# Fourth stage of a quantized separable convolution: pointwise results packed into three PSUM banks, and two banks in turn for one group of the depthwise convolution

**Profiler page.** How to read it: one execution, slowest core, us unless ns; L and a number is a source line. 1 busy time by engine, 2 the same in 40 slices (tenths; PEclk the granted TensorE clock), 3 DMA queues, 4 the chain that set the end, 5 groups by cost and what they waited for, 6 DMA issues and landing times.

```text
span 2736.9 us, 106712 instructions
## 1 busy us (share of the span) xinstructions
PE 1403.0 (51%) x48482; PEld 826.6 (30%) x48482; DVE 1949.8 (71%) x1471; ACT 1413.4 (52%) x995; POOL 101.8 (4%) x175
## 2 busy tenths in 40 slices
PE   0000048777777577777888888872322322322232
PEld 0000036555555322225555555551101100110010
DVE  8999969777786799977888888886444444444444
ACT  0000037666666488877888888873333333333332
POOL 0000011111110000000000000000000000000000
PEclk9999999999998799999999999996556565555655
DMA  9999979999999488876888888897999999999999
GB/s 395 425 425 425 425 322 413 427 408 405 408 404 399 174 287 289 287 265 179 246 246 248 246 245 249 247 296 305 430 430 429 429 430 430 429 430 429 430 429 403
DMA packets 147632, 972.75 MB, mean 355 GB/s; under 512 B 12944, under 2 KB 13200, under 8 KB 86928
## 3 DMA queue, kind: packets, MB, share of 16 engines
q1 hardware_dynamic: 126864, 745.85, 72.7%
q10 hardware_dynamic: 20736, 226.50, 19.6%
HBM read 670.31 MB, written 301.99 MB: 355 GB/s over the span
## 4 chain that ended last, share of the span: by engine, by line
DMA 53%; PE 21%; ACT 12%; DVE 7%; issue 6%; SPq 1%; DVEq 0%; ACTq 0%; POOL 0%
DMA arena<-x 26%; DMA arena<-ints 24%; PE psum L904 14%; ACT arena L735 8%; DVE arena L704 3%; PE psum L891 2%; DMA out<-arena 2%; DVE col L487 2%; PE psum L949 2%; ACT arena L787 2%; ACT arena L749 2%; PE psum L944 2%; PE psum L945 2%; DVE arena L577 0%; PE psum L915 0%
## 5 line engine op out<-in xcount | busy, mean ns | idle before, releaser
L915 PE MATMUL psum<-arena,pw_mat 128*128 128x384 f16 x1536 | 402.6, 403 | 652.1 <-DVE arena L620 553.9
L891 PE MATMUL psum<-arena,diag_pair 32*64 32x384 f16 x18432 | 432.2, 342 | 487.3 <-DVE arena L505 377.2
L735 ACT ACTIVATE arena<-psum 128x1536 int16<-128x1536 f32 (+1 forms) x384 | 492.3, 1289 | 256.1 <-PE psum L891 136.2
L847 ACT ACTIVATE arena<-psum,col 128x1536 f32<-128x1536 f32 x192 | 301.2, 1628 | 563.8 <-PE psum L915 503.6
L891 PEld LDWEIGHTS psum<-arena,diag_pair 32*64 32x64 f16 x18432 | 303.1, 110 | 616.2 <-issue 410.2
L904 PE MATMUL psum<-arena,diag 32*32 32x384 f16 x27648 | 367.5, 328 | 92.0 <-ACT arena L735 79.5
L915 PEld LDWEIGHTS psum<-arena,pw_mat 128*128 128x128 f16 x1536 | 144.7, 113 | 876.7 <-issue 708.8
L620 DVE TENSOR_SCALAR arena<-arena,col 128x6144 int16<-128x6144 int16 x48 | 90.2, 1880 | 440.5 <-DMA arena<-ints 440.5
L904 PEld LDWEIGHTS psum<-arena,diag 32*32 32x32 f16 x27648 | 302.4, 88 | 183.8 <-issue 163.5
L487 DVE TENSOR_REDUCE col<-arena 128x1 f32<-128x3072 f32 x96 | 321.8, 3353 | 29.6 <-DMA arena<-x 29.1
L704 DVE TENSOR_TENSOR arena<-arena 128x3072 f32<-128x3072 f32 x96 | 317.9, 3352 | 14.3 <-ACT arena L847 14.3
(11 more groups left out here) (81 smaller groups left out, 705.5 us busy)
## 6 DMA issues: line engine op xcount, KB each, us to landing
arena<-x SPq DMA_DIRECT2D x282, 1536.0 KB, 29.2
arena<-ints SPq DMA_DIRECT2D x144, 1536.0 KB, 10.8
out<-arena ACTq DMA_DIRECT2D x96, 1536.0 KB, 14.6
ints<-arena ACTq DMA_DIRECT2D x48, 1536.0 KB, 11.8
ints<-arena SPq DMA_DIRECT2D x192, 384.0 KB, 6.0
pww<-pw_w SPq DMA_DIRECT2D x1, 128.0 KB, 2.1
eye_sb<-eyes SPq DMA_DIRECT2D x1, 80.0 KB, 2.0
dwwq<-dw_q SPq DMA_DIRECT2D x1, 45.0 KB, 2.1
```

The source lines that it names most:

```text
L735: nc.scalar.activation(dst, psum[:, bank:bank + banks, 0:TE], ACT.Copy, scale=BITS_ONE).then_inc(evacuated, 1)
L847: nc.scalar.activation(dst, src, ACT.Relu, bias=obias, scale=oscale).then_inc(p5_relu, 1)
L891: last = nc.tensor.matmul(dst.rearrange("p (r w) -> p r w", w=W), diag_pair[i * QUAD:(i + 1) * QUAD, 3 * m + kw, :], four_apart(img1_f16, ...
L915: last = nc.tensor.matmul(psum[:, bank + j, 0:TE], pw_mat[:, v, :], src, start=True, stop=True)
```

**Timings so far.**

| what | before |
|---|---|
| median of 3 runs | 2732.5 us (2730.87 to 2737.52) |
| profiled execution, own time | 2738.66 us |
| profiled execution, span | 2736.9 us |
| granted TensorE clock, mean | 0.838 |
| busy share PE / DVE / ACT | 51% / 71% / 52% |
| busy share PE / DVE / ACT, 1700 to 1800 us (fourth stage) | 84% / 86% / 83% |
| granted clock, DMA share there | 1.00, 0.89 |

**Reference program.**

```python
def fake_quant(x, bits):
    qmax = float(2 ** (bits - 1) - 1)
    scale = jnp.maximum(jnp.max(jnp.abs(x)) / qmax, 1e-08)
    return jnp.clip(jnp.round(x / scale), -qmax - 1.0, qmax) * scale

y = qconv(x, w1, b1, groups=128, pad=1)   # depthwise 3x3
y = qconv(y, p1, pb1, groups=1, pad=0)    # pointwise 128x128
y = relu(y)
y = qconv(y, w2, b2, groups=128, pad=1)   # depthwise 3x3
y = qconv(y, p2, pb2, groups=1, pad=0)    # pointwise 128x128
return relu(y) + x
```

**Modification.** The pointwise result of a step, 1536 columns, goes into banks 0 to 2 (512 columns in each, three matmuls in place of four). The convolution uses banks 3, 4 and 5 for its first three groups, and bank 6 or 7, in turn, for the fourth. ScalarE evicts banks 3 and 4 in one instruction, then the fourth group in another with a semaphore of its own (`p4_evac_rest`), which the convolution waits for one step later; VectorE evicts bank 5. The quantization writes its codes in the order that the three matmuls read, the tile of a step in one run. The running maximum and the store wait for the new semaphore in place of ScalarE's first one.

```diff
-    ACT_BANKS = 3
+    PW_BANKS = 3
+    CONV_BANK = 3
+    ACT_BANKS = 2
+    PWE = NT * TE // PW_BANKS
...
-        HEAD4_EVAC = 1
+        HEAD4_EVAC = 2
...
             def store2(i, c):
-                sp.wait_ge(p4_evac_act, NSTEP * i + (SPC * c + SPC + HEAD4_EVAC))
                 sp.wait_ge(p4_evac_dve, NSTEP * i + (SPC * c + SPC + HEAD4_EVAC))
+                sp.wait_ge(p4_evac_rest, NSTEP * i + (SPC * c + SPC + HEAD4_EVAC))
...
-                nc.vector.tensor_scalar(half_int[h].rearrange("p (j n) -> p j n", j=NT), src, requant[:, 1:2], rbias1,
+                src = src.rearrange("p j (t n) -> p t j n", t=2)
+                nc.vector.tensor_scalar(half_int[h].rearrange("p (t j n) -> p t j n", t=2, j=NT), src, requant[:, 1:2], rbias1,
                                         ALU.mult, ALU.add).then_inc(p4_quant, 1)
...
-                dst = stage2[c % 3].rearrange("p (g t n) -> p g t n", g=NT, t=SPC)[:, ACT_BANKS:NT, t, :]
-                nc.vector.tensor_scalar(dst, psum[:, 4 + ACT_BANKS:8, 0:TE], BITS_ONE, None,
+                dst = stage2[c % 3].rearrange("p (g t n) -> p g t n", g=NT, t=SPC)[:, ACT_BANKS, t, :]
+                nc.vector.tensor_scalar(dst, psum[:, CONV_BANK + ACT_BANKS, 0:TE], BITS_ONE, None,
                                         ALU.mult).then_inc(p4_evac_dve, 1)
...
             def highest4(i, u, first=False):
-                dve.wait_ge(p4_evac_act, NSTEP * i + (2 * u + 2 + HEAD4_EVAC))
                 dve.wait_ge(p4_evac_dve, NSTEP * i + (2 * u + 2 + HEAD4_EVAC))
+                dve.wait_ge(p4_evac_rest, NSTEP * i + (2 * u + 2 + HEAD4_EVAC))
...
-                src = psum[:, 0:NT, 0:TE].rearrange("p j (g w) -> p j g w", w=W)
+                src = psum[:, 0:PW_BANKS, :].rearrange("p b n -> p (b n)").rearrange("p (j g w) -> p j g w", j=NT, w=W)
                 nc.scalar.activation(dst, src, ACT.Relu, bias=rbias2, scale=rscale2).then_inc(p4_relu, 1)
...
+            def evac4(i, k):
+                evac(i, k, CONV_BANK, ACT_BANKS, stage2, p4_conv, p4_stored, 64, p4_stats, 2, p4_evac_act)
+                c, t = divmod(k, SPC)
+                dst = stage2[c % 3].rearrange("p (g t n) -> p g t n", g=NT, t=SPC)[:, NT - 1, t, :]
+                nc.scalar.activation(dst, psum[:, 6 + k % 2, 0:TE], ACT.Copy, scale=BITS_ONE).then_inc(p4_evac_rest, 1)
...
-                    evac(i, k - LAG4, 4, ACT_BANKS, stage2, p4_conv, p4_stored, 64, p4_stats, 2, p4_evac_act)
+                    evac4(i, k - LAG4)
...
-                            dst = psum[j * QUAD:(j + 1) * QUAD, bank + i, 0:TE]
+                            bank = CONV_BANK + i + (k % 2 if i == NT - 1 else 0)
+                            dst = psum[j * QUAD:(j + 1) * QUAD, bank, 0:TE]
...
+            def pointwise4(codes, t):
+                for b in range(PW_BANKS):
+                    src = codes[:, (t * PW_BANKS + b) * PWE:(t * PW_BANKS + b + 1) * PWE]
+                    last = nc.tensor.matmul(psum[:, b, :], pw_mat[:, 0, :], src, start=True, stop=True)
+                return last
...
                 pe.wait_ge(p4_evac_act, PASS2 * n + (k + HEAD4_EVAC))
                 pe.wait_ge(p4_evac_dve, PASS2 * n + (k + HEAD4_EVAC))
+                pe.wait_ge(p4_evac_rest, PASS2 * n + (k - 1 + HEAD4_EVAC))
                 pe.sem_inc(conv_begun, 1)
-                depthwise(k, 4).then_inc(p4_conv, 1)
+                depthwise(k).then_inc(p4_conv, 1)
...
-                    pointwise(0, half_f16[k // 2], k % 2, 0).then_inc(p4_pw, 1)
+                    pointwise4(half_f16[k // 2], k % 2).then_inc(p4_pw, 1)
```

More of the change, by code:

```diff
@@ L58, in separable_convs @@
     NW = NCH * NWC
-    assert C == P and TE == 2 * W and TE <= 512 and NQ % XS == 0 and NCH % 3 == 0 and NWC * WE == HALF and BPP == 3 and PASS2 == SPC
+    assert C == P and TE == 2 * W and TE <= 512 and NQ % XS == 0 and NCH % 3 == 0 and NWC * WE == HALF and BPP == 3 and PASS2 == SPC and PWE == 512
     x_ch = x.rearrange("b c h w -> b c (h w)")
@@ L212, in separable_convs @@
         p4_evac_dve = sem("p4_evac_dve")
+        p4_evac_rest = sem("p4_evac_rest")
         p4_stats = sem("p4_stats")
@@ L805, in _ @@
             act.sem_inc(p4_evac_act, HEAD4_EVAC)
+            act.sem_inc(p4_evac_rest, HEAD4_EVAC)
             act.wait_ge(pool_filled, 2)
@@ L823, in act_step4 @@
                 if k >= LAG4:
-                    evac(i, k - LAG4, 4, ACT_BANKS, stage2, p4_conv, p4_stored, 64, p4_stats, 2, p4_evac_act)
+                    evac4(i, k - LAG4)
                 elif not first:
-                    evac(i - 1, k - LAG4 + NSTEP, 4, ACT_BANKS, stage2, p4_conv, p4_stored, 64, p4_stats, 2, p4_evac_act)
+                    evac4(i - 1, k - LAG4 + NSTEP)
             for k in range(NSTEP):
@@ L833, in _ @@
             for k in range(NSTEP - LAG4, NSTEP):
-                evac(NB - 1, k, 4, ACT_BANKS, stage2, p4_conv, p4_stored, 64, p4_stats, 2, p4_evac_act)
+                evac4(NB - 1, k)
             act.wait_ge(scale_ready, 3)
@@ L895, in depthwise_pairs, with depthwise @@
                 return last
-            def depthwise(k, bank):
+            def depthwise(k):
                 for tap in range(9):
@@ L908, in depthwise, with pointwise5 @@
                 return last
-            def pointwise(v, codes, t, bank):
-                run = codes.shape[1] // NT
+            def pointwise4(codes, t):
[3 more added lines that the diff above has]
+                return last
+            def pointwise5(codes, t, bank):
                 for j in range(NT):
-                    src = codes[:, j * run + t * TE:j * run + (t + 1) * TE]
-                    last = nc.tensor.matmul(psum[:, bank + j, 0:TE], pw_mat[:, v, :], src, start=True, stop=True)
+                    src = codes[:, j * RUN + t * TE:j * RUN + (t + 1) * TE]
+                    last = nc.tensor.matmul(psum[:, bank + j, 0:TE], pw_mat[:, 1, :], src, start=True, stop=True)
                 return last
@@ L985, in _ @@
             pe.wait_ge(p4_evac_dve, NS + HEAD4_EVAC)
+            pe.wait_ge(p4_evac_rest, NS + HEAD4_EVAC)
             with pe.Fori(0, NB) as i:
@@ L990, in _ @@
                     pe.wait_ge(p5_relu, NSTEP * i + (k + 1))
-                    pointwise(1, yring_f16[k // SPC % 3], k % SPC, 4 * (k % 2)).then_inc(p5_pw, 1)
+                    pointwise5(yring_f16[k // SPC % 3], k % SPC, 4 * (k % 2)).then_inc(p5_pw, 1)
 def kernel(x, L0_conv_w1, L0_conv_b1, L0_conv_p1, L0_conv_pb1, L0_conv_w2, L0_conv_b2, L0_conv_p2, L0_conv_pb2):
```

**Effect.** New time over old: 0.9865, so faster.

| what | before | after |
|---|---|---|
| median, us | 2733.81 (2730.87 to 2737.52, 4 runs) | 2697.56 (2692.56 to 2700.53, 4 runs) |
| ratio after to before | | 0.9865, 95% interval 0.9849 to 0.9881 |
| profiled execution, own time / span, us | 2738.66 / 2736.9 | 2692.56 / 2690.8 |
| busy share PE / DVE / ACT, 1700 to 1800 us | 84% / 86% / 83% | 88% / 90% / 92% |
| granted clock there | 1.00 | 1.00 |

The last row is the time from one ReLU to the ReLU 24 steps later, read off ScalarE's timeline; images two to seven agree with one another within 0.02 us. A step is 3.187 us before and 3.011 us after. The kernel got 36 us (1.35% by the ratio) faster.

The account below looks back on a forecast made before the run. The prediction took the convolution and three-bank eviction to bound the kernel before, and a loop through VectorE after: 192 times 0.16 us is 31 us, with rounding 32 us, giving 2700 us, range 2676 to 2720 us.

Parts of the forecast that it names:

- The step before: Fourth stage, 192 steps: 3.16 us a step read from the timeline, rounded up to 3.18 us for the gaps.
- The step after: Fourth stage: a step becomes 3.02 us, 0.16 us less in each of 192 steps.
- The loop that bound before: Fourth stage: the convolution and ScalarE's 1.13 us eviction of three banks, for which the next convolution waits, set the step.
- The new evictions: ScalarE in the fourth stage: at 0.84 ns an element, 0.81 us for two banks and 0.49 us for one.
- third instruction: ScalarE's split eviction: its own work grows to 2.93 us a step, about 2.8 us less overlap, below the step.
- The step said to bind next: VectorE's eviction, minimum, quantization, then TensorE's pointwise product and convolution: 6.07 us for two steps, about 6.0 with overlap.
- the loop of convolution and eviction alone: Fourth stage after the change, convolution and two-bank eviction: 0.02 + 0.81 + 0.12 + 1.90 = 2.85 us a step.
- The strongest way to slower: Quantization's new writing order runs at the minimum's rate, 1.75 instead of 1.07 us: about 2765 us; slower by over 0.3%: 0.09.

**Why the prediction was right.**

The main cause, shown: in the fourth stage the next convolution no longer waits for the whole eviction of the one before, only for two of the three banks that ScalarE empties. This took the step from 3.19 to 3.01 us, which in 192 steps is about 32 to 34 of the 36 us measured (2733.81 to 2697.56 us). It gave no more because another loop then set the step: VectorE's eviction, minimum and quantization, then the pointwise product and the convolution on TensorE, 6.02 us for two steps. With the packing alone the kernel took 2732.10 us, no change; with everything but the turn of the two banks (each convolution waiting for the fourth group of the step directly before) it took 2764.06 us.

Point by point, with the forecast of 2700 us, a range of 2676 to 2720 us, and 0.82 for faster:

- The step before was put at 3.18 us, 3.16 us rounded up for gaps; it was 3.187 us. The 3.16 us counted up to the end of a convolution at 1710.37 and not to the eviction that begins behind it, at 1710.47; with it these two steps take 6.41 us. The step after was put at 3.02 us and was 3.011 us. So the saving was 0.176 us a step where 0.16 was forecast, 33.8 us in 192 steps in place of 31.
- The loop that bound before was said to be convolution plus the 1.13 us eviction of three banks. Shown: the chain of the kernel before is made of these two, and exchanging two operations of VectorE there changed nothing (2735.15 against 2734.44 us).
- The new evictions were estimated from two older lengths at 0.81 us for two banks and 0.49 us for one. They took 810 and 486 ns. The Trainium skill, "ScalarE: Activation LUTs", section "What ACT_TABLE_LOAD costs", gives 186 ns plus 0.833 ns an element for an activation with constants, and some 93 ns of overlap from one to the next. By that, an estimate, they would be 826 and 506 ns; the traces lie 16 to 20 ns lower, and the second starts 0.70 us after the first, an overlap of 0.11 us.
- The splitting adds a third instruction to ScalarE's step and its busy share rose from 83% to 92%; it was said not to bind. Shown: with half of that third instruction left out (486 to 324 ns) the kernel took 2695.68 us, no change.
- The step said to bind next was the loop of VectorE's eviction, minimum, quantization, pointwise product and convolution, 6.07 us for two steps or about 6.0 with the overlap. The trace has 6.02 us, and the pointwise product waits for the quantization in it. The overlap at the border of product and convolution was there (0.07 us); three matmuls did not cost less than four (0.82 us both). Shown: with the minimum left out the kernel took 2678.75 us, 19 us less than the change. This term decided the number: with the loop of convolution and eviction alone (2.85 us a step) I would have forecast some 2670 us.
- The 2.85 us given for the loop of convolution and two-bank eviction was too short. With the minimum left out, where this loop sets the step, a step took 2.91 us: once in four steps the pointwise product starts 0.24 us late and the convolution behind it 0.11 us late, and in two more of the four a hand-over between the engines takes 0.20 us in place of 0.12 or 0.08 us in place of 0.02. It had no part in the sum, as the other loop was longer.
- The strongest way to slower, a quantization at the rate of the minimum, did not happen: 1074 ns before and after.
- Not forecast: the end of the stage, after its last ReLU, took 21.8 us before and 17.2 us after. Other kernels have 19.5 us (packing alone), 20.2 us (VectorE's two operations exchanged on the kernel before), 17.9 us (half of the third instruction left out) and 19.5 us (the same exchange after the change). In these stretches TensorE stands still in the middle of a convolution. One profile of each cannot say how much of the 4.7 us is the change's.

What stays open: how much the order of VectorE's operations costs after the change. Their amount alone does not fill the step: in 300 us VectorE stood 29.4 us ahead of the maximum, 0.59 us in each pair of steps, mostly for ScalarE's eviction of the fourth group. But with the quantization ahead of the minimum and all work kept, the kernel took 2691.87 us, 6 us less than the change and not the 17 us that the opened loop would give. The medians are too close to tell these 6 us from noise; the trace has 71.60 in place of 72.27 us for 24 steps, 5.4 us in all. One round in four was long there, 3.23 us: VectorE came late to its eviction in it, and the pointwise product started 0.24 us late. Which of the two costs the time was not separated.

**What to carry to other kernels.**

When a wait is taken off a loop, look for the next loop before multiplying the saving: add up, from the timeline, the path through each other engine and back, over as many steps as its schedule repeats (here two), and let the longest one set the number. A busy share does not name that loop: taking 0.16 us a step off ScalarE, busy for 92%, changed nothing, and taking 1.6 us in two steps off VectorE, busy for 90%, took 19 us off the kernel, since its minimum stands ahead of the quantization for which TensorE waits. A bank freed by packing brings nothing by itself (ratio 0.9994 with the packing alone); what brings time is the wait that it lets one drop. The Trainium skill says in "Perfetto Trace Analysis", section "Matmuls", to let independent groups rotate through PSUM banks, so that eviction overlaps the next group's matmuls. The traces here agree: with one group in turn over two banks, its eviction ran under the next convolution (1701.71 to 1702.20 us, the convolution from 1701.92) and a step went from 3.19 to 3.01 us.

**What the runs showed of the hardware.**

- Four matmuls of 384 columns and three of 512 take the same 0.82 us from the first start to the last end (1536 columns in both, at a granted clock of 1.00).
- TensorE can stop in the middle of one accumulation, with no semaphore between its matmuls, near the beginning and the end of the stage. Timeline of the kernel before, at the end:

```profile
1842.31 1.85 PE L904 MATMUL psum<-arena,diag 32*32 32x384 f16 x140 [1.27 <-ACT arena L735]
1849.93 0.51 PE L904 MATMUL psum<-arena,diag 32*32 32x384 f16 x4 [5.77 <-issue]
```

The 144 matmuls of this convolution are split into 140 and 4, with 5.77 us between them, while loads of x for the next stage are under way. Where the stops fall goes by the place in the program: the other kernel with the same TensorE code (VectorE's two operations exchanged on the kernel before) has the same split into 140 and 4, with 4.39 us between them. All four kernels with TensorE's code of the change split the last convolution into 1, 128 and 15, and the one with the packing alone into 3, 128 and 13. The length of a stop varies at the same place: the second of the last convolution took 3.14 us after the change, 1.49, 2.31 and 5.33 us in the three others. In the steady part of the stage there is no such stop: from 1500 to 1800 us all of TensorE's idle time ahead of its convolutions stands to the evictions, before and after. Late arrival of the program's code is a guess that fits: the stops lie 127 or 128 matmuls apart, and the queue that the profile calls `instruction` moved one packet from 1847 to 1850 us and one from 1850 to 1855 us in the kernel before. No run here tests it.
- The hand-over from ScalarE's eviction to TensorE's next convolution took 0.09 to 0.14 us before the change, 0.10 to 0.21 us after it, and 0.24 to 0.25 us in the kernel where a convolution waits for the fourth group of the step before.
